# A tail of its own for the units behind the last attention, with the gate and up products in the scores' banks

## The chip, the cores and the metric

One NeuronCore of a Trainium2 chip runs the whole kernel. The metric is the device time of one launch in microseconds (us), taken as the median of several executions. Engines are named as in the profile: PE (TensorE matmul), PEld (its weight loads), DVE (VectorE), ACT (ScalarE), POOL (GpSimd), SP (SyncE, which issues the DMAs).

## What is computed

A transformer layer on 8 x 1024 tokens of width 256, with a normalisation behind each of its two parts:

```python
def reference(tokens, qkv_w, qkv_b, out_w, out_b, w_gate, w_up, w_down):
    q, k, v = heads(tokens @ qkv_w.T + qkv_b)          # 16 heads of 16
    q, k = unit_norm(rotate(q)), unit_norm(rotate(k))
    attn = softmax(q @ k.T * 16 ** -0.5) @ v
    x = layernorm(tokens + attn @ out_w.T + out_b)
    gate, y = fp4(x) @ fp4(w_gate).T, fp4(x) @ fp4(w_up).T   # 704 columns each
    return layernorm(x + fp4(silu(gate) * y) @ fp4(w_down).T)
```

`fp4` quantizes blocks of 16 values along a row to the FP4 grid and back.

## The kernel before

**Units.** The 8192 tokens are 64 tiles of 128 rows. The program on every engine is one loop over units u; in each unit the engine works on several tiles, each at another stage, by fixed lags (`item(u, lag)` is tile u - lag, or nothing outside 0 to 63). Projection of q, k and v is at lag 0, the attention of one group of 4 heads and 512 queries at lag 8 (`a`), its sums at 9, `divide` (attention output times inverse sums) at C0 = 12 (`t0`), the output projection and its residual at C1 = 13 (`t1`), quantization of the normalised row at CQ = 14 (`tq`), gate and up products and quantization of h at C2 = 15 (`t2`), transposes of h and the down products at C3 = 16 (`t3`), second residual and norm at C4 = 17 (`t4`). There are 81 units, 0 to 80. The last attention is issued in unit 71; unit 72 finishes its last two outputs and its sums. Units 73 to 80 have no attention; they are called the tail here.

**Order.** The order of the work in a unit is written out by hand for each engine, and every engine runs its list in that order; a wait at the head holds everything behind it. Semaphores are counted: `wait(engine, name, step, t)` waits until that step of tile t is done.

**One unit of the tail before.** PE: `gate(t2,0)`, `h_transposes(t3,0)`, `up(t2,0)`, `gate(t2,1)`, `h_transposes(t3,1)`, `up(t2,1)`, `down(t3,0)`, `attention_projection(t1)`, `down(t3,1)`, `x_transposes(tq)`, `down(t3,2)`. DVE interleaves the steps of several tiles: `first_norm(tq)`, five steps of `quantize_x1(tq)` mixed with the three of `ffn_residual(t4)`, `gated(t2,0,0)`, `hqT_parts(t3,0)`, `gated(t2,0,1)`, x steps 5 and 6, both `gated(t2,1,*)`, `invert_sums(a)`, then the eight steps of `quantize_h(t2)` mixed with x step 7, `hqT_parts(t3,1)`, `attention_residual(t1)`, `second_norm(t4)` and `divide(t0)`, and `xqT_parts(tq)` last. `xqT_parts` makes the low part of the operand that the next unit's `gate` reads.

**Banks.** PSUM has eight banks here: four for `scores`, one for `pv`, and BA, BB, BC. Gate products (352 columns, half of 704) go to BB, up products to BC, each for both halves in turn, so `gate(t,1)` waits until DVE has read half 0 (`s0`) and `up(t,1)` until `h0`. Output projection and x transposes use BB too, down products BC, both parts of the h transposes BA.

**Split operands.** Each product of two quantized operands is three matmuls (high x high, low x high, high x low) for each 128 rows of the contraction: gate or up of one half is 6 matmuls, down is 18.

**Softmax sums.** The sums of attention item `a` go out with `osb` by DMA, come back by DMA into `sums`, are inverted by DVE (`invert_sums`) and written out again; `divide` reads them through two of four DMAs that SP issues for its tile.

Steps and lines of the profile: L697 to L714 the eight steps of quantization (`x_...` for the row, `h...` for h), L792 divide, L802 to L810 attention residual, L817 first norm, L832 xqT_lo, L840 and L845 the two `gated` steps (s and h), L862 and L866 hqT_lo, L878 to L886 ffn residual, L893 second norm; on ACT L599 tanh, L606 the quantizer's middle step, L613 xqT_hi, L621 and L624 hqT_hi.

Of the kernel before, what the change touches and what calls it, by code (L numbers as in the profile page):

```python
# [5 lines left out]
ALU = mybir.AluOpType  # L6
# [16 lines left out]
def attention_and_fp4_ffn(nc, x, xT, qkv_wT, qkv_b, out_wT, out_b, gate_up_w, down_w,  # L23
# [27 lines left out]
    ATTN = KB  # L51
    C0 = ATTN + QT
    C1, CQ, C2, C3, C4 = (C0 + k for k in (1, 2, 3, 4, 5))
    STEPS = UNITS + C4
    W_PLAN = {ATTN: [None, 0]} | {ATTN + k: [2 * k - 1, 2 * k] for k in range(1, W_TILES // 2 + 1)}
    W_LAST = max(W_PLAN)
    assert W_TILES % 2 == 1 and W_LAST < C2
# [5 lines left out]
    with ExitStack() as ctx:  # L63
# [69 lines left out]
        pv = ctx.enter_context(nc.psum_tensor("pv", [P, NQ], F32))  # L133
        bank = [ctx.enter_context(nc.psum_tensor(f"bank{i}", [P, 512], F32)) for i in range(3)]
        BA, BB, BC = bank


        oS = nc.dram_tensor("attn_outT", [TOKENS // SEQ * H * 2 * HD, SEQ], F32).ap()
# [129 lines left out]
        def _(sp):  # L268
# [37 lines left out]
            for u in range(STEPS):  # L306
# [34 lines left out]
                if t is not None:  # L341
                    wait(sp, "vec_c1", "y", t - 1)
                    sp.dma_start(xb[:], x[t * P:(t + 1) * P, :]).then_inc(d_x, 16)
                t = item(u, C4)
                if t is not None:
                    wait(sp, "vec_c4", "out", t)
                    sp.dma_start(out[t * P:(t + 1) * P, :], y2[:, t % 2, :]).then_inc(d_out[t % 2], 16)
            for i in range(2):
# [6 lines left out]
        def _(pe):  # L355
# [48 lines left out]
            def gate(t, i):  # L404
                if t is None:
                    return
                if i == 0:
                    wait(pe, "vec_xqT", "lo", t)
                    if t == 0:
                        wait(pe, "vec_wg", "lo", GU_TILES - 1)  # L410
                        wait(pe, "vec_wd", "b", DC - 1)
                else:
                    wait(pe, "vec_gate", "s0", t)
                project_parts(BB[:, 0:HALF], (xqT_hi, xqT_lo), (wgu_hi, wgu_lo),
                              slice(i * HALF, (i + 1) * HALF), range(DC), DC).then_inc(S["pe_gate"], 1)

            def up(t, i):
                if t is None:
                    return
                if i == 0:  # L420
                    wait(pe, "vec_c4", "y", t - 2)
                else:
                    wait(pe, "vec_gate", "h0", t)
                project_parts(BC[:, 0:HALF], (xqT_hi, xqT_lo), (wgu_hi, wgu_lo),
                              slice(I + i * HALF, I + (i + 1) * HALF), range(DC), DC).then_inc(S["pe_gate"], 1)

            def h_transposes(t, tb, part):
                if t is None:
                    return
                src = h[:, t % 2, :]  # L430
                if part == 0:
                    wait(pe, "vec_hq", "out", t)
                    wait(pe, "vec_v", "v", UNITS - 1 if tb is None else tb)
                    transposes(BA, src, range(4)).then_inc(S["pe_hT"], 1)
                else:
                    wait(pe, "vec_hT", "a", t)
                    transposes(BA, src, range(4, IC)).then_inc(S["pe_hT"], 1)

            def down(t, part):
                if t is None:  # L440
                    return
                if part == 0:
                    wait(pe, "vec_hT", "a", t)
                    wait(pe, "vec_gate", "h1", min(t + 1, TILES - 1))
                    if t == 0:
                        wait(pe, "vec_wd", "b", DC - 1)
                if part == 1:
                    wait(pe, "vec_hT", "b", t)
                last = project_parts(BC[:, 0:D], (hqT_hi, hqT_lo), (wdn_hi, wdn_lo), slice(0, D),
                                     ((0,), (1, 2, 3), (4, 5))[part], IC)  # L450
                if part == 2:
                    last.then_inc(S["pe_down"], 1)

            def attention_projection(t):
                if t is None:
                    return
                wait(pe, "vec_c0", "onT", t)
                wait(pe, "vec_gate", "s1", t - 2)
                if t == 0:
                    wait(pe, "vec_wd", "b", DC - 1)  # L460
                for c in range(DC):
                    last = pe.matmul(BB[:, 0:D], onT[:, c, :], wout[:, c, :], start=c == 0, stop=c == DC - 1)  # L462
                last.then_inc(S["pe_c1"], 1)
# [38 lines left out]
            for u in range(STEPS):  # L502
# [2 lines left out]
                weights, earlier = weights_of(u), weights_of(u - 1)  # L505
                if u == ATTN:
                    pe.wait_ge(d_late, 16 * N_LATE)
                for m in range(KB // 2):
                    if a is not None:
                        score(a, 2 * m)  # L510
# [33 lines left out]
        def _(act):  # L544
# [49 lines left out]
            def tanh(t, i):  # L594
                if t is None:
                    return
                wait(act, "pe_gate", f"g{i}", t)
                wait(act, "pe_hT", "b", t - 2)
                act.activation(h[:, t % 2, i * HALF:(i + 1) * HALF], BB[:, 0:HALF], ACT.Tanh, scale=0.5)\  # L599
                   .then_inc(S["act_gate"], 1)  # L600

            def steps_of(t, v, e, quant, name):
# [12 lines left out]
            def h_high(t, part):  # L615
                if t is None:
                    return
                if part == 0:
                    wait(act, "pe_hT", "a", t)
                    wait(act, "pe_down", "down", t - 1)  # L620
                    act.activation(hqT_hi[:, 0:4, :], first_half(BA), ACT.Copy).then_inc(S["act_hT"], 1)  # L621
                else:
                    wait(act, "pe_hT", "b", t)
                    act.activation(hqT_hi[:, 4:IC, :], second_half(BA), ACT.Copy).then_inc(S["act_hT"], 1)  # L624

            def weight_steps(w):
                if w is None:
# [18 lines left out]
            for u in range(STEPS):  # L646
# [3 lines left out]
                if u < ATTN:  # L650
                    x_high(ta)
                    qk_high(item(u, 2))
                    square(ta)
                    continue
                if u == ATTN:
                    qk_high(item(u, 2))
# [29 lines left out]
        def _(dve):  # L686
# [147 lines left out]
            def gated(t, i, part):  # L834
# [2 lines left out]
                row = h[:, t % 2, i * HALF:(i + 1) * HALF]  # L837
                if part == 0:
                    wait(dve, "act_gate", f"t{i}", t)
                    dve.scalar_tensor_tensor(row, row, 1.0, BB[:, 0:HALF], ALU.add, ALU.mult)\  # L840
                       .then_inc(S["vec_gate"], 1)
                else:
                    wait(dve, "pe_gate", f"u{i}", t)
                    wait(dve, "vec_gate", f"s{i}", t)
                    dve.tensor_tensor(row, row, BC[:, 0:HALF], ALU.mult).then_inc(S["vec_gate"], 1)  # L845

            def quantize_h(t, *part):
                if t is None:
# [7 lines left out]
            def hqT_parts(t, part):  # L856
# [6 lines left out]
                       .then_inc(S["vec_hT"], 1)  # L863
                else:
                    wait(dve, "act_hT", "b", t)
                    dve.tensor_tensor(hqT_lo[:, 4:IC, :], second_half(BA), hqT_hi[:, 4:IC, :], ALU.subtract)\  # L866
                       .then_inc(S["vec_hT"], 1)

            def ffn_residual(t, *part):
# [53 lines left out]
            for u in range(STEPS):  # L923
# [15 lines left out]
                a, t0, t1, tq = item(u, ATTN + 1), item(u, C0), item(u, C1), item(u, CQ)  # L939
                t2, t3, t4 = item(u, C2), item(u, C3), item(u, C4)  # L940
                weights, earlier = weights_of(u), weights_of(u - 1)
                if u > ATTN:
                    squared_norms(tb)
                else:
# [55 lines left out]
        def _(pool):  # L1000
# [31 lines left out]
            for u in range(STEPS):  # L1032
# [3 lines left out]
                second = ("vec_c4", "pool_c4", ("vec_c4", "out"), mv2, ve2, rs2)  # L1036
                if u == C1 - 1:
                    pool.wait_ge(d_late, 16 * N_LATE)
                if u < ATTN:
                    inverse_norms(ta)  # L1040
                    continue
# [50 lines left out]
```

## Time and profile before

| | before |
|---|---|
| median of 3 runs | 1645.15 us (1644.76 to 1645.36) |
| profiled execution, its own time | 1644.34 us |
| its span | 1642.6 us |
| PE / DVE / ACT / POOL busy in the span | 1509.6 / 1199.4 / 1322.7 / 884.9 us |
| from the first gate product of unit 73 to the end | 1541.57 to 1642.6 us |
| mean granted clock of TensorE | 0.98 |

Times inside the trace are us from the start of the span. A busy share is that of one engine; an engine that waits in its written order counts as idle, whatever stands behind the wait. The granted clock is 1.00 at 2.4 GHz and 0.50 at 1.2 GHz; a stretch between shows a mean of both.

### The profile page before, as it was taken

What the parts mean: (1) busy time and instruction counts of PE and PEld (TensorE: products, weight loads), DVE (VectorE), ACT (ScalarE), POOL (GpSimd) and SP (SyncE); (2) the same over time, 40 slices, a digit from 0 to 9 for tenths busy, and PEclk for the clock granted to TensorE, in tenths of its full rate; (3) what the DMA queues carried; (4) which work ended last, traced back from release to release, by engine and by line L of the source; (5) the groups of instructions that cost most, each with busy time, mean ns of one, the idle gap of its engine ahead of it and who ended that gap; (6) DMA issues with size and microseconds to landing.
All of it is one profiled execution on the core that took longest, in us unless ns stands there. A gap on an engine that the chain in (4) does not pass through costs nothing.

```text
span 1642.6 us, 30116 instructions
## 1 busy us (share of the span) xinstructions
PE 1509.6 (92%) x10402; PEld 810.8 (49%) x10402; DVE 1199.4 (73%) x2778; ACT 1322.7 (81%) x1758; POOL 884.9 (54%) x679
## 2 busy tenths in 40 slices
PE   3477789999999999999999999999999999999765
PEld 2322224555555555555555555555555555555665
DVE  4565467777777777777777777877778777666886
ACT  1178879988899888998889998898988899999321
POOL 5645546666566665666656666666665664111210
PEclk9989989999999999999999999999999999999887
DMA  3312232222222222222222222222222221111100
GB/s 99 67 43 59 62 69 63 56 65 69 66 72 56 63 69 65 73 60 59 69 66 72 55 63 69 66 72 61 58 69 66 72 58 54 40 40 39 52 23 13
DMA packets 235239, 99.22 MB, mean 60 GB/s; under 512 B 158544, under 2 KB 226256, under 8 KB 235088
## 3 DMA queue, kind: packets, MB, share of 16 engines
q1 hardware_dynamic: 234656, 96.45, 22.8%
q8 instruction: 83, 1.36, 0.4%
q10 hardware_dynamic: 432, 0.85, 0.2%
q14 instruction: 68, 0.56, 0.1%
HBM read 38.01 MB, written 25.69 MB: 39 GB/s over the span
## 4 chain that ended last, share of the span: by engine, by line
PE 81%; DVE 6%; ACT 6%; issue 4%; DMA 1%; SPq 1%; POOL 0%; DVEq 0%; POOLq 0%; ACTq 0%
PE bank L395 34%; PE pv L387 25%; PE scores L372 15%; ACT prob L558 4%; PE bank L401 4%; PE bank L462 3%; DMA osum<-inverse_sums 1%; ACT qk L584 1%; DVE qk L229 1%; DVE h_v L706 1%; DVE h_am L697 1%; DVE h_v L711 0%; DMA prob<-in_qkv_wT 0%; DVE h_v L709 0%; ACT h_e L606 0%
## 5 line engine op out<-in xcount | busy, mean ns | idle before, releaser
L558 ACT ACTIVATE prob<-scores 128x1024 f32<-128x1024 f32 x1024 | 994.7, 1029 | 91.9 <-PE scores L372 90.5
L387 PE MATMUL pv<-prob,vbuf 128*32 128x512 f32 x4096 | 500.1, 606 | 0.0
L1012 POOL TENSOR_TENSOR rnorm<-ssqc,mhalf 128x32 f32<-128x32 f32 x64 | 363.8, 5684 | 5.4
L372 PE MATMUL scores<-qT,kT 64*128 64x512 f16 x2048 | 328.9, 385 | 38.1 <-ACT prob L558 36.4
L1026 POOL TENSOR_TENSOR ve<-mv,epsb 128x1 f32<-128x1 f32 x128 | 68.4, 534 | 439.1 <-DVE mv L810 374.9
L372 PEld LDWEIGHTS scores<-qT,kT 64*128 64x128 f16 x2048 | 80.3, 93 | 346.7 <-ACT prob L558 258.0
L387 PEld LDWEIGHTS pv<-prob,vbuf 128*32 128x32 f32 x4096 | 107.8, 110 | 260.1 <-issue 259.9
L229 POOL TENSOR_TENSOR qk<-rot_c,qk 128x512 f16<-128x512 f32 x112 | 131.6, 1197 | 178.1 <-ACT qk L584 178.1
L395 PE MATMUL bank<-wgu_hi,xqT_hi 128*128 128x352 f32 x512 | 193.1, 377 | 18.4 <-DVE xqT_lo L832 18.4
L395 PE MATMUL bank<-wgu_hi,xqT_lo 128*128 128x352 f32 x512 | 168.8, 330 | 0.0
L395 PE MATMUL bank<-wgu_lo,xqT_hi 128*128 128x352 f32 x512 | 168.0, 328 | 0.0
L840 DVE SCALAR_TENSOR_TENSOR h<-h,bank 128x352 f32<-128x352 f32 x128 | 66.7, 521 | 121.4 <-ACT h L599 120.9
L395 PE MATMUL bank<-wqkv_hi,xT_hi 128*128 128x512 f32 (+1 forms) x256 | 100.6, 393 | 51.1 <-DVE vbuf L751 31.8
L395 PE MATMUL bank<-wdn_hi,hqT_hi 128*128 128x256 f32 x384 | 127.2, 331 | 12.4 <-DVE hqT_lo L866 7.5
L395 PEld LDWEIGHTS bank<-wgu_hi,xqT_hi 128*128 128x128 f32 x512 | 99.5, 194 | 59.8 <-issue 40.2
L395 PE MATMUL bank<-wdn_hi,hqT_lo 128*128 128x256 f32 x384 | 108.9, 284 | 0.0
L395 PE MATMUL bank<-wdn_lo,hqT_hi 128*128 128x256 f32 x384 | 108.7, 283 | 0.0
L606 ACT ACTIVATE h_e<-h_v 128x704 bf16<-128x704 f32 (+1 forms) x77 | 57.0, 740 | 58.4 <-DVE h_v L706 58.4
L395 PEld LDWEIGHTS bank<-wgu_hi,xqT_lo 128*128 128x128 f32 x512 | 100.2, 196 | 0.0
L395 PEld LDWEIGHTS bank<-wgu_lo,xqT_hi 128*128 128x128 f32 x512 | 99.3, 194 | 0.0
L599 ACT ACTIVATE h<-bank 128x352 f32<-128x352 f32 x128 | 61.6, 481 | 44.9 <-PE bank L395 44.9
L395 PEld LDWEIGHTS bank<-wdn_hi,hqT_hi 128*128 128x128 f32 x384 | 73.1, 190 | 48.9 <-issue 38.7
(84 smaller groups left out, 2673.9 us busy)
## 6 DMA issues: line engine op xcount, KB each, us to landing
attn_outT<-osb SPq DMA_DIRECT2D x64, 256.0 KB, 2.0
xT_s<-in_xT SPq DMA_DIRECT2D x64, 128.0 KB, 2.2
oraw<-attn_outT SPq DMA_DIRECT2D x128, 64.0 KB
osum<-inverse_sums SPq DMA_DIRECT2D x128, 64.0 KB
xb<-in_x SPq DMA_DIRECT2D x64, 128.0 KB, 2.5
out<-y SPq DMA_DIRECT2D x64, 128.0 KB, 1.9
h<-in_gate_up_w SPq DMA_DIRECT2D x11, 128.0 KB, 2.1
kT<-qk SPq DMA_TRANSPOSE x64, 3.2
```

The costliest lines, as they stand in the source:

```text
L229: eng.tensor_tensor(dst, qkn[:, heads, :][:, :, None, :].broadcast_to([P, H, 2, HD]), high_slots(t)[:, which, :, :, :], ALU.subtract).then ...
L372: last = pe.matmul(scores[:, p, ab, :], kT[rows, k_pair + p, j * P:(j + 1) * P], qT[rows, q_pair + p, :], start=True, stop=True, tile_posi ...
L387: last = pe.matmul(pv[r:r + 2 * HD, :], values, prob[:, (a * KB + j) % 3, hh, :], start=j == 0, stop=j == KB - 1, tile_position=(0, r))
L395: last = pe.matmul(out_, lhsT[l][:, c, :], rhs[w][:, c, cols], start=(c, l, w) == (0, 0, 0), stop=(c, l, w) == (of - 1, 0, 1))
L401: last = pe.transpose(out_[:, k * P:(k + 1) * P], src[:, c * P:(c + 1) * P], ident[:])
L462: last = pe.matmul(BB[:, 0:D], onT[:, c, :], wout[:, c, :], start=c == 0, stop=c == DC - 1)
L558: act.activation(prob[:, (a * KB + j) % 3, 2 * p:2 * p + 2, :], scores[:, p, :, :], ACT.Exp, scale=SM_SCALE).then_inc(S["act_exp"], 1)
L599: act.activation(h[:, t % 2, i * HALF:(i + 1) * HALF], BB[:, 0:HALF], ACT.Tanh, scale=0.5)\
L606: act.activation(e, v, ACT.Abs, scale=STEP_SCALE).then_inc(S[name], 1)
L840: dve.scalar_tensor_tensor(row, row, 1.0, BB[:, 0:HALF], ALU.add, ALU.mult)\
L1012: pool.tensor_tensor(rnorm[:, t % 2, :], ssqc[:], mhalf[:].broadcast_to([P, 2 * H]), ALU.pow)\
L1026: pool.tensor_tensor(ve[:], mv[:, 1:2], epsb[:], ALU.add).then_inc(S[name], 1)
```

## The change

From unit 72 on, PE, ACT, DVE and POOL have an order of their own, written as a branch `if u >= TAIL`. Gate and up products of tiles 57 to 63 go to the four banks of `scores`, one for each half of each; the second part of the h transposes of tiles 56 to 63 goes to `pv`; the waits follow the new owners of the banks. The second residual and norm move from lag 17 to lag 16, so unit 72 does those of tiles 55 and 56, and there is one unit less (80). On all units two waits are added that hold for the whole kernel: `vec_hT b` of the tile before in `h_transposes`, `pe_down` of the tile before in `h_high` part 1. On SP only the output's DMA moves with the lag.

```diff
     C1, CQ, C2, C3, C4 = (C0 + k for k in (1, 2, 3, 4, 5))
-    STEPS = UNITS + C4
+    TAIL = UNITS + ATTN
+    STEPS = UNITS + C3
...
         BA, BB, BC = bank
+        def tail_unit(t, lag):
+            return t is not None and t + lag >= TAIL
+        def gate_bank(t, i):
+            return (scores[:, i, 0, 0:HALF], scores[:, i, 1, 0:HALF]) if tail_unit(t, C2) else (BB[:, 0:HALF], BC[:, 0:HALF])
+        def hT_bank(t, part):
+            return pv if part == 1 and tail_unit(t, C3) else BA
...
                     sp.dma_start(xb[:], x[t * P:(t + 1) * P, :]).then_inc(d_x, 16)
-                t = item(u, C4)
-                if t is not None:
+                for t in (item(u, C4) if u <= TAIL else None, item(u, C3) if u >= TAIL else None):
+                    if t is None:
+                        continue
...
                         wait(pe, "vec_wd", "b", DC - 1)
-                else:
+                if tail_unit(t, C2):
+                    wait(pe, "act_exp", f"e{KB - 1}{i}", UNITS - 1)
+                    wait(pe, "vec_gate", f"s{i}", t - 1)
+                elif i == 1:
                     wait(pe, "vec_gate", "s0", t)
-                project_parts(BB[:, 0:HALF], (xqT_hi, xqT_lo), (wgu_hi, wgu_lo),
+                project_parts(gate_bank(t, i)[0], (xqT_hi, xqT_lo), (wgu_hi, wgu_lo),
...
                     return
-                if i == 0:
+                if tail_unit(t, C2):
+                    wait(pe, "vec_gate", f"h{i}", t - 1)
+                elif i == 0:
...
                     wait(pe, "vec_gate", "h0", t)
-                project_parts(BC[:, 0:HALF], (xqT_hi, xqT_lo), (wgu_hi, wgu_lo),
+                project_parts(gate_bank(t, i)[1], (xqT_hi, xqT_lo), (wgu_hi, wgu_lo),
...
                     wait(pe, "vec_v", "v", UNITS - 1 if tb is None else tb)
+                    wait(pe, "vec_hT", "b", t - 1)
...
                 else:
-                    wait(pe, "vec_hT", "a", t)
-                    transposes(BA, src, range(4, IC)).then_inc(S["pe_hT"], 1)
+                    if tail_unit(t, C3):
+                        wait(pe, "act_post", "osb", UNITS - 1)
+                        wait(pe, "vec_hT", "b", t - 1)
+                    else:
+                        wait(pe, "vec_hT", "a", t)
+                    transposes(hT_bank(t, part), src, range(4, IC)).then_inc(S["pe_hT"], 1)
...
                     wait(pe, "vec_hT", "a", t)
-                    wait(pe, "vec_gate", "h1", min(t + 1, TILES - 1))
+                    if tail_unit(t, C3):
+                        wait(pe, "vec_gate", "h1", TAIL - C2 - 1)
+                        wait(pe, "vec_c4", "y", t - 1)
+                    else:
+                        wait(pe, "vec_gate", "h1", min(t + 1, TILES - 1))
...
                 wait(pe, "vec_c0", "onT", t)
-                wait(pe, "vec_gate", "s1", t - 2)
+                wait(pe, "vec_gate", "s1", min(t - 2, TAIL - C2 - 1))
+                if tail_unit(t, C1):
+                    wait(pe, "vec_xqT", "lo", t - 2)
...
                     pe.wait_ge(d_late, 16 * N_LATE)
+                if u >= TAIL:
+                    if ap is not None:
+                        output(ap, KB - 2)
+                        output(ap, KB - 1)
+                    gate(t2, 0)
+                    up(t2, 0)
+                    h_transposes(t3, None, 0)
+                    h_transposes(t3, None, 1)
+                    gate(t2, 1)
+                    up(t2, 1)
+                    down(t3, 0)
+                    down(t3, 1)
+                    down(t3, 2)
+                    attention_projection(t1)
+                    x_transposes(tq)
+                    continue
...
                 wait(act, "pe_hT", "b", t - 2)
-                act.activation(h[:, t % 2, i * HALF:(i + 1) * HALF], BB[:, 0:HALF], ACT.Tanh, scale=0.5)\
+                act.activation(h[:, t % 2, i * HALF:(i + 1) * HALF], gate_bank(t, i)[0], ACT.Tanh, scale=0.5)\
...
                     wait(act, "pe_hT", "b", t)
-                    act.activation(hqT_hi[:, 4:IC, :], second_half(BA), ACT.Copy).then_inc(S["act_hT"], 1)
+                    wait(act, "pe_down", "down", t - 1)
+                    act.activation(hqT_hi[:, 4:IC, :], second_half(hT_bank(t, part)), ACT.Copy).then_inc(S["act_hT"], 1)
...
                     square(ta)
+                    continue
+                if u >= TAIL:
+                    attention_sums(ap)
+                    tanh(t2, 0)
+                    h_high(t3, 0)
+                    h_high(t3, 1)
+                    steps_of(tq, x_v[:], x_e[:], "vec_xq", "act_xe")
+                    tanh(t2, 1)
+                    steps_of(t2, h_v[:], h_e[:], "vec_hq", "act_he")
+                    xq_high(tq)
...
                     wait(dve, "act_gate", f"t{i}", t)
-                    dve.scalar_tensor_tensor(row, row, 1.0, BB[:, 0:HALF], ALU.add, ALU.mult)\
+                    dve.scalar_tensor_tensor(row, row, 1.0, gate_bank(t, i)[0], ALU.add, ALU.mult)\
...
                     wait(dve, "vec_gate", f"s{i}", t)
-                    dve.tensor_tensor(row, row, BC[:, 0:HALF], ALU.mult).then_inc(S["vec_gate"], 1)
+                    dve.tensor_tensor(row, row, gate_bank(t, i)[1], ALU.mult).then_inc(S["vec_gate"], 1)
...
                     wait(dve, "act_hT", "b", t)
-                    dve.tensor_tensor(hqT_lo[:, 4:IC, :], second_half(BA), hqT_hi[:, 4:IC, :], ALU.subtract)\
+                    dve.tensor_tensor(hqT_lo[:, 4:IC, :], second_half(hT_bank(t, part)), hqT_hi[:, 4:IC, :], ALU.subtract)\
...
                 weights, earlier = weights_of(u), weights_of(u - 1)
+                if u >= TAIL:
+                    if u == TAIL:
+                        ffn_residual(t4, 0, 1, 2)
+                    first_norm(tq)
+                    quantize_x1(tq, *range(5))
+                    gated(t2, 0, 0)
+                    gated(t2, 0, 1)
+                    hqT_parts(t3, 0)
+                    hqT_parts(t3, 1)
+                    quantize_x1(tq, 5, 6, 7)
+                    gated(t2, 1, 0)
+                    gated(t2, 1, 1)
+                    quantize_h(t2, *range(5))
+                    invert_sums(a)
+                    if u == TAIL:
+                        second_norm(t4)
+                    ffn_residual(t3, 0, 1, 2)
+                    attention_residual(t1, 0, 1, 2)
+                    quantize_h(t2, 5, 6)
+                    xqT_parts(tq)
+                    quantize_h(t2, 7)
+                    second_norm(t3)
+                    divide(t0)
+                    continue
...
                     pool.wait_ge(d_late, 16 * N_LATE)
+                if u >= TAIL:
+                    for t in (t4 if u == TAIL else None, item(u, C3)):
+                        inverse_deviation(t, *second, 0)
+                        inverse_deviation(t, *second, 1)
+                    inverse_deviation(t1, *first, 0)
+                    inverse_deviation(t1, *first, 1)
+                    bias_x(tx)
+                    continue
```

## Rows read from the trace of the kernel before

**Rows 1.** The page, part 4: the chain that ended last, shares of the span.
```profile
PE 81%; DVE 6%; ACT 6%; issue 4%; DMA 1%; SPq 1%; POOL 0%; DVEq 0%; POOLq 0%; ACTq 0%
```

**Rows 2.** Windows: length, busy us (and instructions) by engine, PEclk, DMA share.
```profile
1541.57:1556.18 14.61, 10.14 (x55) 9.08 (x55) 13.19 (x35) 3.29 (x7) 3.18 (x6) 0.85 0.12 36
1556.18:1572.26 16.08, 11.27 (x55) 10.19 (x55) 13.28 (x35) 3.29 (x7) 3.18 (x6) 0.82 0.11 33
...
1616.71:1630.50 13.79, 9.68 (x48) 8.84 (x49) 9.35 (x20) 2.60 (x5) 0.74 (x2) 0.75 0.03 10
1630.50:1642.60 12.10, 5.58 (x24) 4.68 (x24) 3.77 (x12) 0.98 (x2) 1.48 (x4) 0.64 0.06 22
```

**Rows 3.** Waits of PE, 1541.57 to 1616.71: total us, times, longest.
```profile
PE bank L395 <- DVE xqT_lo L832: 15.7, 5, 3.7
PE bank L395 <- DVE hqT_lo L866: 4.9, 5, 1.7
PE bank L395 <- DVE h L845: 3.5, 5, 0.7
```

**Rows 4.** Waits of DVE, 1556.18 to 1572.26.
```profile
DVE h L840 <- ACT h L599: 1.0, 2, 0.7
DVE h L845 <- PE bank L395: 0.6, 2, 0.4
DVE h_v L709 <- ACT h_e L606: 0.5, 1, 0.5
DVE hqT_lo L862 <- ACT hqT_hi L621: 0.5, 1, 0.5
```

**Rows 5.** Timeline of DVE: start, duration, engine, line, operation, shapes.
```profile
1585.64 0.88 DVE L714 TENSOR_TENSOR h<-h_v,h_sc 128x704 f32<-128x704 f32 x1
1586.44 0.42 DVE L832 TENSOR_TENSOR xqT_lo<-bank,xqT_hi 128x256 fp32r<-128x256 f32 x1
1586.78 0.48 DVE L817 TENSOR_SCALAR x<-x,mv,rs 128x256 f32<-128x256 f32 x1
1587.29 0.42 DVE L697 TENSOR_REDUCE x_am<-x 128x16 f32<-128x256 f32 x1
1587.75 0.17 DVE L699 TENSOR_SCALAR x_sc<-x_am 128x16 f32<-128x16 f32 x1
...
1588.20 0.24 DVE L701 RECIPROCAL x_am<-x_sc 128x16 f32<-128x16 f32 x1
...
1588.66 0.16 DVE L703 TENSOR_SCALAR x_am<-x_am 128x16 f32<-128x16 f32 x1
...
1588.88 0.40 DVE L706 TENSOR_TENSOR x_v<-x,x_am 128x256 f32<-128x256 f32 x1
1589.58 0.52 DVE L840 SCALAR_TENSOR_TENSOR h<-h,bank 128x352 f32<-128x352 f32 x1 [0.30 <-ACT h L599]
```

**Rows 6.** Timeline of unit 72: DMA issues and the divide.
```profile
1533.25 0.56 SPq L323 DMA_DIRECT2D inverse_sums<-sums  x1
...
1537.14 0.58 SPq L339 DMA_DIRECT2D osum<-inverse_sums  x1
...
1539.95 0.43 DVE L792 TENSOR_TENSOR onT<-oraw,osum 128x256 f32<-128x256 f32 x1 [0.71 <-DMA osum<-inverse_sums]
```

**Rows 7.** Timeline of the unit that starts at 1556.18, and one PE row of a later one.
```profile
1558.10 1.05 PE L401 MATMUL bank<-ident,h 128*128 128x128 f32 x4
...
1559.19 0.60 ACT L621 ACTIVATE hqT_hi<-bank 128x512 fp32r<-128x512 f32 x1 [0.39 <-PE bank L401]
...
1595.48 1.03 PE L462 MATMUL bank<-wout,onT 128*128 128x256 f32 x4
```

**Rows 8.** The chain in order of time, last unit but one: start, us, what.
```profile
1630.50 1.13 PE bank L401 x4
...
1633.03 0.70 PE bank L401 x2
...
1634.65 3.15 PE bank L395 x15
```

## The prediction

> **What bounds the kernel now.** I read the chain first: over the whole span it runs on PE for 81% [rows 1]. That is the attention, 1541 of 1643 us, and no instruction of it changes but two waits a unit. They stand behind steps that ended a unit earlier (the low h parts and the down products of the tile before), so I cost them at nothing; what covers them is PE's queue of matmuls and ACT's other waits at the same place. What can move is the last 101 us. The reader should see there [rows 2] that no engine is full: in the two units shown PE is busy 10.1 of 14.6 and 11.3 of 16.1 us, DVE 13.2 and 13.3. Six units follow one another from 1541.57 to 1630.50, 14.82 us on average, and then comes the last tile's way out.
>
> Then the waits. PE waits for three things only [rows 3]: five times, 3.1 us each, for `xqT_lo`, about 1 us for the second part of `hqT_lo`, 0.7 us for h. DVE waits 2.6 us in the unit of 16.08 [rows 4]: 1.0 for tanh, 0.6 for the up products, 0.5 for the middle step of h, 0.5 for the high h part. So a unit is one loop: `xqT_lo` releases the gate products; PE goes through gate, transposes and up to the end of the second half; DVE makes h, quantizes it and comes to the next `xqT_lo`. In the first half PE sets the time, in the second DVE, and DVE is nearly full in both: 13.5 us of list (16.08 - 2.6).
>
> **What the new banks are worth.** These remove the waits of `gate(t,1)` for s0, `up(t,1)` for h0 and the second h transposes for the first low part. None of the three is among PE's waits [rows 3]: PE ran from gate 0 to up 1 without a stop. In these units that is worth 0, and the down products that start earlier feed nothing late. Only in the last unit of the chain does the second transpose wait show: PE's four transposes start at 1630.50, the two of the second part at 1633.03, the last 15 down matmuls at 1634.65 [rows 8]. With a bank of their own the two follow at once, ACT's and DVE's second parts run right behind the first ones, and the 15 matmuls start some 1.0 us earlier (behind DVE's second part at about 1633.3 and the first three down matmuls, 3 x 0.21 us, from 1633.0): **-1.0 us**. Bounds: 0.6 (the first three down matmuls slower) and 1.4.
>
> **What the new order costs DVE.** The old list alternates between tiles, so that most instructions don't need the one in front. The rows show what that gives: `xqT_lo` lasts 0.42 us and the next, independent one starts after 0.34; h L714 lasts 0.88 and the next starts after 0.80. The dependent pair L697, L699 has 0.46 from start to start for a duration of 0.42 [rows 5]. Turning an independent pair into a dependent one so costs 0.08 + 0.04 = 0.12 us. In the new list these turn: three in the five x steps, s0 to h0, x step 6 to 7, two in the first five h steps, two in the ffn residual, one in the attention residual, h step 5 to 6. That is 11, less a little for pairs of small instructions that overlap by 0.06: **+1.2 us** a unit. The work itself is the same. DVE's list becomes 13.5 + 1.2 = 14.7 us.
>
> The Trainium skill ("VectorE: DVE Perf Modes", section "The DRAIN you can't avoid") states that the next instruction doesn't start until the pipe has emptied and that a semaphore between two costs nothing. By that rule the order would cost 0 and not 1.2. The starts in [rows 5] differ from it, since independent ones start before the end of the one in front. What it would do here is the first rival below, some 1640.6 us instead of 1645.4.
>
> **What DVE still waits for.** Count from the end of `xqT_lo`. DVE comes to `hqT_lo` part a after the last step of h (0.80), second norm and divide (0.34 each), first norm (0.5), five x steps (0.46 + 0.20 + 0.27 + 0.20 + 0.33), s0 and h0 (1.0): 4.45 us. PE needs gate 0 and, now ahead of the transposes, up 0: at 1.2 GHz gate 0 takes 1.93 us to the transposes' start (1556.18 to 1558.10 [rows 2, 7]), up 0 another 1.75, the four transposes 1.05, then ACT 0.60 [rows 7]: 5.45, so a wait of 1.0 us. Where the clock has gone to 2.4 GHz after some 3.3 us, as in units with a mean of 0.85 [rows 2], up 0's end and the transposes are 0.7 faster: wait 0.3. Both occur about equally often before (units of 14.6 and of 15.5 to 16.1), so I take 0.65. The other waits of [rows 4] are filled: s0, s1, h1 and the middle step of h come later in DVE's list than what they wait for, by my count by 0.3 to 1.5 us. A unit is then 14.7 + 0.65 = **15.35 us**, 15.0 to 15.7.
>
> **Unit 72 and the sums.** `invert_sums` moves behind five h steps (2.5 us), `hqT_lo` b and x step 7 (0.7), and pays five turned pairs (0.6): the write of the inverse sums moves from 1533.25 to about 1537.1. SP then has this issue, its landing and four issues more; the divide came 6.7 us after the first of them [rows 6], so it is now at 1543.8. DVE has a second ffn residual and second norm in this unit (1.4 us) and the turned pairs, against that the divide with its stall of 0.71 and the last step of h now stand behind `xqT_lo`. I get `xqT_lo` ready at 1541.65 (before 1541.52), and a divide that stalls DVE by 1.3 us. Bounds of the stall: 0 (DVE later) and 2.6 (twice that). It takes the place of the wait for `hqT_lo` in unit 73.
>
> **The sum, against the profile's own time.** Gate 0 of unit 73 at 1541.7. Unit 73: 14.7 + 1.3 = 16.0, to 1557.7. Three units at 15.35: 1603.8. Unit 77 has no attention residual (-1.0) and no divide (-0.35), but waits 0.3 longer: 14.3, to 1618.1. Unit 78 has no x row; PE sets the first half as before, the ffn residual fills DVE's wait for the middle step of h: 13.7 (before 13.79), h ready at 1631.8. Before it was 1630.50: **+1.3 us**. Less 1.0 in unit 79: +0.3. The unit that is dropped, 80, held only the last tile's residual, norm and store, which the chain still needs: 0. So 1644.34 + 0.3 = 1644.6 in the profiled execution. Its time lies 0.8 below the median, which gives **1645.4 us**.
>
> **Rivals.**
> - *Faster: the order costs DVE nothing.* If the turned pairs were free, DVE's list stays 13.5. Then six of the eleven pairs lie behind h1 and come off in full (0.7 a unit); of the five ahead of it half is eaten by a longer wait for `hqT_lo`: -1.0 a unit, five units -5, with the +0.3 some 1640.6 us. It would also be the outcome if DVE's waits all vanish. For it: in the new list each DVE step stands later behind what it waits for. Against it: the spacing in [rows 5]. It decides if turned pairs cost under 0.04 us. This is 15%.
> - *Slower: PE's clock stays at 1.2 GHz through the down products.* PE's work is now packed into the front of the unit and is followed by about 5 us with only two x transposes; before, down products were spread over it. At 1.2 GHz, 24 gate and up matmuls at 0.29, 18 down ones at 0.21 [rows 8], six transposes at 0.26 and the projection at 2 x 1.03 [rows 7] end 14.4 us after the start, and the attention residual, the last h steps and `xqT_lo` still follow, 3.2 us: 17.6 a unit, +2.3 for five units, 1657 us. If the low clock lasts past up 1 (about 9 us) only in some units, half of that, 1651. Against it: in every unit shown the clock went up while PE was working through gate and up, and they are longer in one piece now. The last two windows, with a mean of 0.75 and 0.64 [rows 2], show that it doesn't always. 15%.
> - *Slower by SP's chain.* If the divide of unit 72 stalls by 2.6 instead of 1.3, and the wait is 1.0 in each unit, +1.3 + 1.4 and up to 0.6 in unit 78 make +3.6: 1649. 8%.
> - *Nothing changes at all:* the banks remove waits that weren't there and the order fills DVE's waits with its own gaps. This is my forecast in effect; 62% with its own range of 1643.5 to 1647.5.
>
> **Chances and range.** A difference under 0.2% (3.3 us) can't be told from no change here. Forecast within it: 62%, plus a few per cent of each rival. Faster 15%, within 64%, slower 21%. The range reaches to the first case below and to the partial one above: 1640.5 to 1650.5.
>
> **What would show it.** Right: gate 0 of unit 73 near 1541.7; DVE's list without waits near 14.7; one wait of DVE a unit, `hqT_lo` for ACT, 0.3 to 1.0; the divide of unit 72 near 1543.8 with a stall; PE without waits for s or h; first-part and second-part transposes back to back in the last unit. Wrong: units of 14 us (turned pairs free), a granted clock near 0.5 with DVE waiting at L878 or L802 (the clock), or PE waiting in the attention part, which I hold unchanged.

## Result: a little slower, inside what counted as no change

| | before | changed |
|---|---|---|
| median (20 runs each) | 1644.53 us | 1647.8 us |
| range | 1642.78 to 1647.19 | 1645.35 to 1652.5 |
| profiled execution, its time / span | 1644.34 / 1642.6 | 1649.07 / 1647.3 |
| ratio of times | | 1.0016, 95% interval 1.001 to 1.0023 |

The ratio is about +2.6 us (the medians differ by 3.3), under the bound of 0.2%, and its interval excludes 1: the changed kernel is slower, by less than what the prediction counted as a change. A second measurement of the same two kernels gave 1.0013 (1.0004 to 1.0022).

The changed kernel's windows, each from the end of one `xqT_lo` to the next (unit 72 first, then 73 to 77, unit 78 to the first h transpose of unit 79, and the rest; columns as in [rows 2]: the engines are PE, PEld, DVE, ACT, POOL, then come the granted clock, the DMA share and GB/s):

```profile
1529.73:1545.15 15.42, 9.73 (x70) 7.75 (x62) 13.78 (x39) 3.88 (x8) 3.48 (x6) 0.97 0.08 24
1545.15:1561.65 16.50, 11.06 (x54) 10.16 (x54) 14.36 (x35) 3.28 (x7) 3.43 (x6) 0.71 0.20 59
1561.65:1576.61 14.96, 9.55 (x54) 8.87 (x54) 14.15 (x35) 3.28 (x7) 4.02 (x6) 0.84 0.12 37
1576.61:1592.26 15.65, 10.56 (x54) 9.82 (x54) 14.25 (x36) 3.28 (x7) 4.03 (x6) 0.83 0.11 34
1592.26:1607.22 14.96, 9.60 (x54) 8.91 (x54) 14.15 (x35) 3.28 (x7) 4.02 (x6) 0.84 0.03 9
1607.22:1621.84 14.62, 9.49 (x50) 9.18 (x50) 12.55 (x30) 3.17 (x7) 1.97 (x3) 0.73 0.04 11
1621.84:1635.76 13.92, 8.86 (x48) 8.59 (x49) 10.38 (x22) 2.59 (x5) 2.04 (x3) 0.75 0.03 9
1635.76:1647.30 11.54, 5.75 (x24) 5.05 (x24) 2.73 (x8) 0.87 (x2) 0.74 (x2) 0.65 0.07 23
```

Against [rows 2]: the number of DVE instructions in a unit is the same, but DVE is busy 14.15 us and not 13.2. The durations of the single instructions add up to 15.3 us in the unit of 14.96 and to 14.9 in the old unit of 14.60, so of the 0.95 us some 0.4 is longer instructions, and the rest is overlap between neighbours that is no longer there. The unit of 14.96 is DVE's list from end to end, without a wait. Its waits in units 73 to 77 (compare [rows 4]) and those of PE ([rows 3]):

```profile
DVE hqT_lo L919 <- ACT hqT_hi L667: 1.6, 2, 1.0
DVE onT L849 <- DMA osum<-inverse_sums: 1.3, 1, 1.3
DVE h L902 <- PE scores L409: 0.5, 1, 0.5
```

```profile
PE bank L415 <- DVE x L859: 12.6, 4, 3.5
PE scores L409 <- DVE xqT_lo L889: 10.9, 5, 2.2
```

The old waits for tanh and the middle step of h are gone, as intended. Of the 8.1 us that DVE waited in units 73 to 77 before, 3.4 are left, and 1.3 of these are the one stall for the DMA; what filled the rest is DVE's own list.

**Where the first profile's 4.7 us lie.** The end of the first `xqT_lo` of unit 72 moved from 1526.20 to 1529.73, so 3.5 us of the 4.7 lie ahead of any changed order, and the tail is 116.4 before, 117.6 after. All of the 3.5 has arisen by 300 us into the span: the load of `xT_s` for tile 18 was issued at 298.9 and 302.8, and from tile 22's to tile 62's the two kernels took 910.6 and 910.4. Over all twelve profiles of this study the unit 72 marker lies between 1524.7 and 1529.7, in no relation to what was edited. So spans can't be compared; below, **tail** is the span less that marker. The tail of one profile has chance in it too: the table's two profiles of the changed kernel differ by 0.8 us, and experiment 2 shows 3 us that come from the clock alone.

| kernel | unit 72 | 73 | 74 | 75 | 76 | 77 | 78 | 79 to residual | tail |
|---|---|---|---|---|---|---|---|---|---|
| before | 15.3 | 14.6 | 16.1 | 14.7 | 15.5 | 14.3 | 13.8 | 7.3 | 116.4 |
| before + waits | 15.9 | 14.4 | 13.9 | 15.5 | 14.4 | 15.6 | 13.9 | 7.3 | 115.6 |
| changed | 15.4 | 16.5 | 15.0 | 15.7 | 15.0 | 14.6 | 13.9 | 6.8 | 117.6 |
| changed, again | 15.4 | 16.5 | 15.3 | 15.6 | 15.2 | 14.6 | 14.2 | 6.8 | 118.4 |
| *predicted* | | *16.0* | *15.35* | *15.35* | *15.35* | *14.3* | *13.7* | *6.3* | |
| old, pv for part 2 | 16.1 | 14.4 | 13.9 | 15.5 | 14.4 | 14.0 | 12.3 | 6.4 | 111.7 |
| changed, h transposes first | 14.9 | 16.3 | 14.8 | 15.3 | 14.8 | 14.3 | 14.6 | 6.8 | 116.5 |
| changed, early inversion | 15.4 | 15.3 | 15.6 | 15.2 | 15.6 | 14.1 | 13.4 | 6.8 | 116.0 |
| changed, alternating DVE | 14.3 | 15.7 | 14.7 | 14.6 | 14.1 | 14.1 | 13.9 | 6.7 | 112.7 |
| all three | 14.0 | 14.6 | 13.5 | 13.5 | 14.6 | 13.8 | 14.2 | 6.8 | 109.6 |
| old + unread matmuls | 16.0 | 14.6 | 13.9 | 13.6 | 13.3 | 13.4 | 12.3 | 7.3 | 109.0 |
| changed + unread matmuls | 15.4 | 16.0 | 15.0 | 15.0 | 15.0 | 13.2 | 13.6 | 6.3 | 114.2 |
| all three + unread matmuls | 14.0 | 13.3 | 13.3 | 13.3 | 13.3 | 12.7 | 13.9 | 6.7 | 105.4 |

The mean tail of the old list (first two rows) is 116.0, of the changed one 118.0: +2.0, which agrees with 1.0013 to 1.0016. The table's units run from the end of one `xqT_lo` to the next, unit 78 to the first h transpose of unit 79.

### The profile page after: what moved, and what is told of

It reads as the page before. It is cut to its first block, busy times and chain, and to the rows that moved or that the text cites. A ratio compares the mean times of both kernels' runs of the same rounds, so it can differ in the third digit from the quotient of the medians.

```text
span 1647.3 us, 30201 instructions
## 1 busy us (share of the span) xinstructions
PE 1508.4 (92%) x10402; PEld 813.0 (49%) x10402; DVE 1204.8 (73%) x2778; ACT 1321.0 (80%) x1758; POOL 890.3 (54%) x679
## 4 chain that ended last, share of the span: by engine, by line
PE 79%; DVE 8%; ACT 6%; issue 4%; SPq 1%; DMA 1%; POOL 0%; DVEq 0%; POOLq 0%; ACTq 0%
PE bank L409 32%; PE pv L401 25%; PE scores L386 15%; ACT prob L604 4%; PE bank L415 3%; PE bank L492 3%; PE scores L409 1%; DVE h_v L766 1%; ACT qk L630 1%; DVE h_am L754 1%; DVE qk L242 1%; DMA osum<-inverse_sums 1%; DVE rot_c L834 0%; DMA prob<-in_qkv_wT 0%; DVE x_v L766 0%
## 5 line engine op out<-in xcount | busy, mean ns | idle before, releaser
L409 PE MATMUL bank<-wgu_hi,xqT_hi 128*128 128x352 f32 x456 | 168.3, 369 | 0.0
L409 PE MATMUL bank<-wgu_hi,xqT_lo 128*128 128x352 f32 x456 | 146.9, 322 | 0.0
L409 PE MATMUL bank<-wgu_lo,xqT_hi 128*128 128x352 f32 x456 | 146.7, 322 | 0.0
L897 DVE SCALAR_TENSOR_TENSOR h<-h,bank 128x352 f32<-128x352 f32 x114 | 59.4, 521 | 115.1 <-ACT h L645 114.9
L409 PEld LDWEIGHTS bank<-wgu_hi,xqT_hi 128*128 128x128 f32 x456 | 85.7, 188 | 39.6 <-issue 39.6
L798 DVE TENSOR_TENSOR qk<-bank,qkvb 128x512 f32<-128x512 f32 x64 | 44.3, 692 | 72.8 <-PE bank L409 72.8
L789 DVE TENSOR_TENSOR xT_lo<-xT_s,xT_hi 128x256 fp32r<-128x256 f32 x64 | 35.8, 560 | 83.7 <-ACT xT_hi L612 83.5
L409 PEld LDWEIGHTS bank<-wqkv_hi,xT_hi 128*128 128x128 f32 x256 | 52.3, 204 | 82.9 <-issue 55.4
L409 PE MATMUL bank<-wqkv_lo,xT_hi 128*128 128x512 f32 (+1 forms) x256 | 92.9, 363 | 0.0
```

What stands on the lines that cost most here:

```text
L409: last = pe.matmul(out_, lhsT[l][:, c, :], rhs[w][:, c, cols], start=(c, l, w) == (0, 0, 0), stop=(c, l, w) == (of - 1, 0, 1))
L798: dve.tensor_tensor(qk[:], BA[:, 0:2 * D], qkvb[:, 0:2 * D], ALU.add).then_inc(S["vec_qk"], 1)
L897: dve.scalar_tensor_tensor(row, row, 1.0, gate_bank(t, i)[0], ALU.add, ALU.mult)\
```

## Experiments

Every ratio is against the kernel before, measured beside the edited one (5 to 12 runs of each edited kernel).

**1. The two waits on all units, alone.**

```diff
                     wait(pe, "vec_v", "v", UNITS - 1 if tb is None else tb)
+                    wait(pe, "vec_hT", "b", t - 1)
...
                     wait(act, "pe_hT", "b", t)
+                    wait(act, "pe_down", "down", t - 1)
```

> The kernel before with only the two waits that the change adds on all units (h transposes for the low h parts of the tile before, high part b for the down products of the tile before). Theory A, the waits stand behind steps long done: ratio 1.000 within the interval, and the interval from one x load to the next in the attention part stays 22.75 to 22.77 us. Rival, they cost their share of the difference that does not lie in the tail (the median moved by some 3.3 us, the profiled tail by 1.2): about +2 us, ratio 1.0012, spread evenly as 0.03 to 0.04 us a unit.

Ratio 0.9998 (0.9989 to 1.0007), and 910.3 us between the two loads named above, 22.76 us a tile. The waits are free, the rival falls.

**2. The second h transposes in pv's bank, in the old order.** With the two waits of experiment 1.

```diff
-                    wait(pe, "vec_hT", "a", t)
-                    transposes(BA, src, range(4, IC)).then_inc(S["pe_hT"], 1)
+                    if hT_bank(t, 1) is pv:          # from unit 73 on
+                        wait(pe, "act_post", "osb", UNITS - 1)
+                        wait(pe, "vec_hT", "b", t - 1)
+                    else:
+                        wait(pe, "vec_hT", "a", t)
+                    transposes(hT_bank(t, 1), src, range(4, IC)).then_inc(S["pe_hT"], 1)
```

> The kernel before with one part of the change alone: the second part of the h transposes goes to the bank of pv from unit 73 on. Theory: the second transposes follow the first at once in the last unit; from the first transpose of the last unit to its residual 6.3 to 6.8 us instead of 7.3, total -0.5 to -1.0 us (ratio 0.9994 to 0.9997), and nothing in units 73 to 78. Rival: the second transposes were waited for elsewhere too, then the units of 14.3 to 16.1 us become shorter, by 0.3 or more each.

Ratio 0.9986 (0.9975 to 0.9997). The last unit is 6.35 us instead of 7.3. Its clocks are those of the last unit of experiment 7, which has the old bank and takes 7.30: transposes at 2.4 GHz, all 18 down matmuls at 1.2. So the bank is worth 0.95 us there, as expected. Its units 72 to 76 repeat those of experiment 1 to 0.2 us; units 77 and 78 are 1.5 and 1.6 shorter, unit 78 with a granted clock of 1.00 throughout:

```profile
1613.08:1625.34 12.26, 7.40 (x48) 6.69 (x49) 9.40 (x20) 2.56 (x5) 0.74 (x2) 1.00 0.03 11
```

Unit 78 of experiment 7, where this bank isn't changed but the clock is 1.00 as well, takes 12.28. So unit 78's gain is the clock's. Unit 77's is too: there PE does the same at the same times in experiments 1 and 2 up to the matmul 2.68 us behind the marker, and of the twelve matmuls from there the last starts at 6.05 in experiment 1 (0.29 from start to start, 1.2 GHz) and at 4.62 here (0.16, 2.4 GHz). The first instruction of this unit into the new bank comes behind them, at 4.79. So it wasn't a wait removed by the bank that made unit 77 shorter, and the rival (the wait showed elsewhere too) falls: some 3 us of this profile's tail came from an earlier rise of the clock.

**3. h transposes ahead of the first up products.**

```diff
                     gate(t2, 0)
-                    up(t2, 0)
                     h_transposes(t3, None, 0)
+                    up(t2, 0)
                     h_transposes(t3, None, 1)
```

(On DVE h0 goes behind the first low h part.)

> The changed kernel with the h transposes ahead of the first up products on PE, and h0 behind the first low h part on DVE. Theory: DVE's wait for the high h part (1.0 us in two of five units) goes, against that h0 may wait up to 0.4: units 74 to 77 at 14.6 to 15.0 instead of 14.6 to 15.65, total -1 us. Rival, the clock phase and not the place of the transposes sets these units: they stay at 14.6 to 15.7.

Ratio 1.0002 (0.999 to 1.0013); units 74 to 77 at 14.3 to 15.3 where 14.6 to 15.0 was expected, tail 116.5. The wait for the first high h part goes (0.2 left in one unit), 0.3 for the second comes in two. The tail is 1.1 to 1.9 us shorter than the changed kernel's two; by the ratios it can't be told from it.

**4. Inversion of the sums ahead of the quantization of h.**

```diff
+                    invert_sums(a)
                     quantize_h(t2, *range(5))
-                    invert_sums(a)
```

> The changed kernel with the inversion of the softmax sums ahead of the quantization of h instead of behind five of its steps. Theory: the inverse sums leave 2.7 us earlier, the divide of unit 72 no longer stalls DVE (1.33 us in the profile of the changed kernel), unit 73 is 16.5 - 1.3 = 15.2 us, or up to 1.0 longer than that when the wait for the high h part comes back in its place. Total -0.3 to -1.3 us. Rival: the stall's place is taken by the wait of the first norm for GpSimd's reciprocal root, then the gain is under 0.3.

Ratio 1.0008 (0.9999 to 1.0016). Unit 73 is 15.25 instead of 16.50 us and its stall for the DMA has gone; 0.5 of wait for the high h part stands in its place. Unit 73 is as expected; the times are not clear of those of the changed kernel.

**5. The changed kernel again.** No edit.

> The changed kernel itself once more, beside the kernel before on the same chip. Theory: +1.2 us from the tail as in its first profile, the rest of the first difference is chance in the first 300 us: the profile's tail, from the first low x part of unit 72 to the end, is again 118 us, and the head differs from the first profile by more than 1 us. Rival: the head is again 3.5 us longer than that of the kernel before.

Tail 118.4, unit 72 marker at 1525.5 instead of 1529.7. So the head's 3.5 us don't belong to the change.

**6. The same instructions on DVE, alternating.** The core of the new list:

```diff
-                    quantize_x1(tq, *range(5))
-                    gated(t2, 0, 0)
...
+                    quantize_x1(tq, 1, 2, 3)
+                    gated(t2, 0, 0)
+                    quantize_x1(tq, 4)
...
+                    quantize_h(t2, 0, 1, 2)
...
+                    ffn_residual(t3, 0)
+                    quantize_h(t2, 3)
+                    ffn_residual(t3, 1)
+                    quantize_h(t2, 4)
```

Second norm and divide move to the head of the next unit, between first norm and x steps; the later x and h steps and the two residuals alternate in the same way.

> The changed kernel, PE's order and banks as they are, but DVE's list in units 72 to 79 alternates between tiles as the old one did (same instructions, 14 fewer dependent neighbours). Theory, a turned pair costs 0.12 us: DVE's list is 1.5 us shorter, the wait for the high h part grows by half of that, units 74 to 76 come to 14.0 to 14.9 us (15.0 to 15.65 now), total -3 to -5 us. Rival, turned pairs cost nothing because the engine empties between any two instructions: units stay at 15.0 to 15.7, total 0.

Ratio 0.9974 (0.9963 to 0.9984), tail 112.7, 5.3 us less than the changed kernel's mean, though unit 73 now waits 2.1 us for the inverse sums. In unit 74 DVE is busy 13.3 us again and waits 1.0 for the high h part:

```profile
1555.08:1569.75 14.67, 10.96 (x54) 10.22 (x54) 13.33 (x35) 3.28 (x7) 3.13 (x6) 0.73 0.12 37
```

14.67 - 1.0 is a list of 13.7 us, against 14.96. In unit 74 of the changed kernel 21 of DVE's instructions start behind the end of the one in front, here 10 beside the one that waits: 1.29 us for 11, or 0.12 each. Neighbours that depend on one another, and so wait for one another's semaphore, cost time; the rival falls. They can be read in the changed kernel's timeline of DVE (start, duration):

```profile
1567.82 0.42 DVE L768 SCALAR_TENSOR_TENSOR x_v<-x_e,x_v 128x256 f32<-128x256 bf16 x1
1568.28 0.43 DVE L771 TENSOR_TENSOR x_v<-x_v,x_sc 128x256 f32<-128x256 f32 x1
1568.62 0.51 DVE L897 SCALAR_TENSOR_TENSOR h<-h,scores 128x352 f32<-128x352 f32 x1
```

L771 needs L768 and starts 0.46 after it; L897 doesn't need L771 and starts 0.34 after it. Both first ones last 0.42 to 0.43. A pair s, h costs more: h starts 0.62 behind s, which lasts 0.51.

**7. Unread matmuls in PE's idle stretches, old order.** Their results are never read. One wait for the last exponentials stands ahead of them in unit 72, not shown here.

```diff
+                if UNITS + ATTN <= u < UNITS + C2 - 1:
+                    for k in range(12):
+                        pe.matmul(scores[:, k % 2, 0, 0:HALF], wdn_hi[:, k % IC, 0:P],
+                                  wgu_hi[:, 0, 0:HALF], start=True, stop=True)
```

> The kernel before with 12 matmuls of 352 columns that nobody reads, behind the down products in units 72 to 78, into the idle banks of the scores. Theory, the low clock costs what PE-bound stretches lose: gate 0 starts at 2.4 GHz, the first half of a unit is 1.0 to 2.5 us shorter, DVE's list of 13.5 us then bounds: units 73 to 77 at 13.5 to 14.0 instead of 14.3 to 16.1, total -4 to -6 us. Rival, DVE already sets the unit: less than 1 us gained, or a loss where the 12 matmuls delay gate 0 (they take 1.9 us at 2.4 GHz and 3.5 at 1.2, in an idle stretch of 3.0).

Ratio 0.9958 (0.9944 to 0.9971). The granted clock is 0.88 in unit 73 and 1.00 in units 74 to 78, and the unit comes down to DVE's list (unit 76, which has 33 instructions; unit 75, with 35, is 13.55 with 0.2 of waits):

```profile
1586.54:1599.83 13.29, 10.78 (x66) 9.38 (x66) 12.73 (x33) 3.37 (x7) 2.96 (x5) 1.00 0.04 12
```

Units 73 to 77 average 13.7 us, against 15.0 and 14.8 in the two profiles of the old order without these matmuls. So the 1.2 GHz stretches cost 1.0 to 1.3 us a unit. PE now waits for s0, four times and 0.8 us in all. Of the three waits that the new banks remove it is the only one that shows here; in experiment 1 it shows once, with 0.2 us. The tail of 109.0 is shorter by 7.0 than the mean of the old order's two.

**8. The same in the changed kernel.** 10 matmuls ahead of the x transposes, 8 behind, 20 in unit 78. `fill(t, n)` waits for s0 of tile t and issues n of them.

```diff
                     attention_projection(t1)
+                    fill(t2, 20 if tq is None else 10)
                     x_transposes(tq)
+                    fill(t2, 0 if tq is None else 8)
```

> The changed kernel with matmuls that nobody reads in PE's idle stretches of units 72 to 78: 10 ahead of the x transposes, 8 behind them, 20 in unit 78, each of 352 columns into one of the scores' banks. Theory, DVE's list of 15.0 us bounds a unit whatever the clock: units 74 to 76 stay at 14.9 to 15.0, only the wait for the high h part (0.2 to 1.0 in the two profiles) and the half clock of unit 78 (up to 1.5) go; tail 114.5 to 116.5 us against 117.6 and 118.4, and well above the 109.0 of the old order with fillers. Rival, the changed order loses through the clock (mean 0.71 to 0.84 in its units): then units of 13.5 to 14 as in the old order with fillers, tail about 110.

Ratio 0.9991 (0.998 to 1.0001), tail 114.2, just under the 114.5 to 116.5 that was expected. At clocks of 0.94 to 0.97 units 74 to 76 take 14.98, 14.97 and 14.97 with no wait of DVE at all: the old order at a clock of 1.00 takes 13.3 to 13.9 (experiment 7), the new one 15.0. That is the price of the order, by itself; the rival, the clock, falls for these units.

```profile
1557.39:1572.37 14.98, 11.78 (x74) 10.75 (x72) 14.17 (x36) 3.28 (x7) 4.03 (x6) 0.97 0.12 37
```

**9. New banks, alternating DVE list, transposes first, early inversion.** The edits of 3, 4 and 6 together. Where experiment 3's edit meets DVE's list of experiment 6:

```diff
-                    gated(t2, 0, 1)
                     hqT_parts(t3, 0)
+                    gated(t2, 0, 1)
```

> The new banks with the alternating DVE list, the h transposes ahead of the first up products, and the early inversion. Theory: DVE list 13.2 us, waits at most 0.5: units 74 to 77 at 13.2 to 13.9 us, total -6 to -8 us against the changed kernel and -4 to -6 against the kernel before (ratio about 0.997). Rival, PE at 1.2 GHz or GpSimd's root bounds the unit: 14.5 us or more, ratio 0.999 or above.

Ratio 0.9954 (0.9941 to 0.9968), tail 109.6. The two units of 13.5 have no wait. Units 73, 76 and 77 wait 0.6 to 0.7 for the middle step of x and 0.4 for up; the first two of these take 14.6, the rival's 14.5 and more, where 13.2 to 13.9 was expected for units 74 to 77.

**10. The same with the unread matmuls: the fastest version.** The edit of experiment 8 on the kernel of experiment 9.

> The kernel with new banks, alternating DVE list, h transposes first and early inversion, with the same unread matmuls in PE's idle stretches. Theory, both limits go: units 74 to 77 at 13.2 to 13.5, unit 78 at 12.3 to 12.8 (14.2 without them), the last unit 1 to 2 us shorter when it starts at 2.4 GHz; tail 104 to 107 us against 109.6, total ratio 0.992 to 0.994. Rival, the 18 matmuls a unit delay what follows them: units at 14 and more.

Median 1634.49 us, ratio 0.9936 (0.9921 to 0.9952). Four units of 13.31 to 13.33 us with no wait of DVE and a clock of 1.00:

```profile
1555.82:1569.13 13.31, 11.33 (x72) 10.41 (x72) 13.05 (x35) 3.36 (x7) 3.13 (x6) 1.00 0.14 41
```

Missed: unit 78 stays at 13.9 (clock 0.87) and the last unit at 6.7. PE still idles 2.6 us ahead of unit 78 and 2.2 ahead of the last unit, because the unread matmuls run out before `xqT_lo` and h are there, and both units begin at 1.2 GHz.

## Why the prediction was right, point by point

- **The sum.** 1645.4 us with 1640.5 to 1650.5 was forecast and "no change that can be told" as likeliest; 1647.8 was measured, which is 0.3 above the narrower range of 1643.5 to 1647.5. Forecast for the tail: +0.3; measured: +1.2 and +2.0 against the first profile. Counted from the marker, the first profile is over the forecast by 0.5 in unit 73, under it by 0.5 in units 74 to 76 together, and over it by 0.3, 0.2 and 0.45 in units 77, 78 and 79; in the second, units 74 to 76 are over it by 0.1 and unit 78 by 0.5. So the class of the outcome was right, and part of the closeness is errors that cancel.
- **DVE's list, +1.2 us a unit.** The mechanism is shown by experiments 6 and 8. The size was off: the list is 14.96 and not 14.7. The 0.3 is not in the pairs but in one instruction that I had costed as unchanged: the second norm of y (L950) takes 0.82 us in units 74 to 76, where its new place puts it beside GpSimd's addition for x, and 0.41 where no addition runs beside it. In experiment 6, where the first norm of x stands in that place, it is the first norm that takes 0.82, and the second takes 0.40: it goes by the place, not by the instruction. That GpSimd is the cause is seen from this coincidence in all the profiles; no run takes the addition away. The rows:

```profile
1545.86 0.41 DVE L950 TENSOR_SCALAR y<-y,mv,rs 128x256 f32<-128x256 f32 x1
...
1562.36 0.82 DVE L950 TENSOR_SCALAR y<-y,mv,rs 128x256 f32<-128x256 f32 x1
```

```profile
1561.69 1.34 POOL L1100 TENSOR_TENSOR xb<-xb,outb 128x256 f32<-128x256 f32 x1
```

- **The rule of the Trainium skill** ("VectorE: DVE Perf Modes", "The DRAIN you can't avoid") that the next instruction doesn't start before the pipe is empty: the prediction left out what the section adds, that a next instruction that isn't held starts earlier. The runs agree with that addition: independent instructions start 0.08 us before the end of the one in front. So the section doesn't stand against [rows 5], and the 0 us that the prediction drew from it doesn't follow. Reordering alone moved 5.3 us.
- **The wait for the high h part, 0.3 or 1.0.** It was 0, 0.6, 0, 1.0 in units 74 to 77 of the first profile and 0.3, 0.6, 0.2, 1.0 in the second. PE's side was counted well: where DVE waits, the low part starts 5.46 to 5.47 us behind the marker in the first profile, 5.45 in the forecast (whose printed terms give 5.33). DVE's side wasn't: without a wait it comes to the part 4.79 us behind the marker and not 4.45, since the second norm ahead of it is the longer one. So over units 74 to 76 the mean wait was 0.2 and 0.37 instead of 0.65, which in both profiles made up for the second norm's 0.3 a unit or most of it. Unit 77, whose wait was forecast right, has 0.5 us more for the second up product, which wasn't forecast.
- **The stall of the divide.** Forecast 1.3 us, measured 1.33; the write of the inverse sums left 11.1 us after the unit 72 marker and the divide started 6.8 us behind it (6.7 forecast). Unit 73 came to 16.5 instead of 16.0: the first norm, the next instruction, took 0.94 us instead of 0.48, again beside GpSimd.
- **The last unit, -1.0.** Measured -0.55 (7.32 to 6.77) in both profiles. The transposes do run back to back and the first down matmul comes 2.53 us behind the first transpose, as forecast. What the bank gives was right: experiments 2 and 7, with equal clocks in this stretch, differ by 0.95. The mis-sized piece is the run of down matmuls, which in the changed kernel stays at 1.2 GHz to its end:

```profile
1635.76 1.13 PE bank L415 x4
...
1638.29 4.22 PE bank L409 x18
```

18 matmuls in 4.22 us, 0.21 from start to start. The 3.15 us for 15 that I took from [rows 8] ended at 2.4 GHz (the last four start 0.12 apart), which is worth the missing 0.4 us.
- **Banks worth nothing in units 73 to 78.** Borne out for `pv`'s bank by experiment 2. For the scores' banks it rests on PE's waits: no run tries them alone in the old order. With PE's clock at 1.00 one of the three waits shows, 0.8 us in all (experiment 7). Nor was the second norm's move from lag 17 to 16 tried alone.
- **Waits on all units free.** Right (experiment 1).
- **The rival of PE at 1.2 GHz through the down products** didn't come: in units 74 to 76 of the first profile the clock was 0.83 to 0.84, in the worst unit 0.71, and DVE's longer list set the unit. But the clock was a larger lever than I gave it: I treated it as a fixed cost of each unit, and keeping it up was worth 6 to 7 us in the old order (experiment 7).

The rival of a free order is worth 1640.4 by its own terms (1645.4 less 5.0), not 1640.6; nothing hangs on it.

What stays open: why experiment 2's ratio is better than its 1.0 us explains (its interval reaches from -0.5 to -4 us; its profile had an early clock, and no run says how often that comes), and what makes the first 300 us vary by up to 4.9 us.

## What to carry to other kernels

On an engine that is nearly full, alternate between independent pieces of work: here a chain written in one piece cost about 0.12 us for each neighbour that depends on the one in front, a unit of 15.0 us (experiment 8) against 13.3 (experiment 10) for the same 35 instructions without a wait in either. Removing waits was worth nothing here while the engine behind them had a list as long as the unit; add up the list first. And where PE idles between bursts, see what its granted clock is at the start of each burst before you reorder anything.

## What the runs showed that was not expected

- 12 unread matmuls a unit in PE's idle stretches raised the granted clock of the old order's units, 0.80 to 0.95 before, to 1.00 (0.88 in unit 73), and made the whole kernel 0.42% faster (1638.8 against 1644.97 us) though PE then does more.
- A DVE instruction of 128x256 with two pointer scalars took 0.82 us beside a GpSimd addition of the same size, and 0.41 without it; the GpSimd addition took 1.34 there, 1.08 in the alternating list and mostly 1.0 in the old order.
- Kernels with the same instructions up to unit 72, but for the two free waits, reach it between 1524.7 and 1529.7 us. The granted clock of the first 100 us doesn't explain it: from 37 to 94 us it was 0.50 in the one that came last (1529.7) and 0.51 in one of the first (1525.1).
